# Dense products in spread parts, and in the long tiles scores and exponentials in two halves of two heads

### What does this kernel compute?

```python
def _L0_attn_ref(x, ...):                      # H = 16, hd = 64, L = 32
    qkv = x @ c_attn_w.T + c_attn_b
    q, k, v = heads of jnp.split(qkv, 3, axis=2)
    q_lat = q @ q2l_w.T + q2l_b
    k_lat = k @ kv2l_w.T + kv2l_b
    v_lat = v @ kv2l_w.T + kv2l_b
    q_lat = q_lat * cos + _rotate_half(q_lat) * sin
    k_lat = k_lat * cos + _rotate_half(k_lat) * sin
    q_for_k = q_lat @ wqk_w.T + wqk_b
    att = jnp.einsum('bhql,bhkl->bhqk', q_for_k, k_lat) * L ** (-0.5)
    att = softmax(where(causal, att, -inf))
    y_lat = jnp.einsum('bhqk,bhkl->bhql', att, v_lat)
    y = y_lat @ l2o_w.T + l2o_b
    return merge_heads(y) @ cproj_w.T + cproj_b

def _L0_ffn_ref(x, weight, disha):             # weight 1024 x 1024, disha 64 x 1024
    result = jnp.einsum('bsd,od->bso', x, weight)
    pooled = x.reshape(*x.shape[:-1], 16, 64).sum(axis=-2)
    return result + pooled @ disha

x = x + 0.5 * _L0_ffn_ref(_layernorm(x), ...)
x = x + _L0_attn_ref(_layernorm(x), ...)
x = x + 0.5 * _L0_ffn_ref(_layernorm(x), ...)
```

### What does the change do?

Each unit of F1, QK, V and F2 is laid down in four parts of two matmuls, and each CP in two parts. `_plan` puts the parts one by one into the order by their share of the cost. Only the last part signals, and only the first waits for the bank. In tiles 2 and 3 (`split`), the scores and the exponential of a chunk are laid down as two halves of two heads each, SA and SB: SA waits for the half A exponential of the chunk before, SB for its half B, and some of the fill stands between them. PV still takes all four heads at once. The pace at which the fill is laid out changes a little too (0.98 in place of 0.94 where there is work of a tile behind, the weave of ahead and behind without its factor of 0.9, and up to 4 units of cost where one whole unit stood between the scores and PV of diagonal chunks).

```diff
--- before.py
+++ after.py
@@ -121,17 +121,36 @@
 COST = {"F1": 8, "QK": 8, "V": 8, "F2": 8, "CP": 5, "R": 3, "T2": 4, "T3": 4, "NQ": 1, "NK": 1}
 
 
+PARTS = {"F1": 4, "QK": 4, "V": 4, "F2": 4, "CP": 2}
+
+
+def _split(o):
+
+
+    out = []
+    for k in o:
+        n = PARTS.get(k[0], 1)
+        out += [("part", k, p, n) for p in range(n - 1)] + [k]
+    return out
+
+
+def _share(k):
+
+    u = k[1] if k[0] == "part" else k
+    return COST.get(u[0], 0) / PARTS.get(u[0], 1)
+
+
 def _cost(o):
-    return sum(COST.get(k[0], 0) for k in o)
+    return sum(_share(k) for k in o)
 
 
 def _weave(a, c):
 
-    ta, tc = max(_cost(a), 1), max(_cost(c), 1)
+    ta, tc = max(sum(COST.get(k[0], 0) for k in a), 1), max(sum(COST.get(k[0], 0) for k in c), 1)
     o, da, dc = [], 0, 0
     a, c = list(a), list(c)
     while a or c:
-        if a and (not c or 0.9 * da / ta <= dc / tc):
+        if a and (not c or da / ta <= dc / tc):
             k = a.pop(0)
             da += COST.get(k[0], 0)
         else:
@@ -159,37 +178,42 @@
     nt = seq // T
     ns = bpc * nt
     behind = [k for n in (_behind_of(s, nt, ns) if s >= 0 else []) for k in _behind(n)]
-    fill = _weave(_ahead(s + 1) if s + 1 < ns else [], behind)
+    fill = _split(_weave(_ahead(s + 1) if s + 1 < ns else [], behind))
     if not 0 <= s < ns:
         return fill
     t = s % nt
     n = 4 * t + 4
     wide = [0.85 + 1.71 * (1 - max(0, c - 4 * t) / 4) for c in range(n)] * 4
     total, span = _cost(fill), sum(wide)
-    o = [("S", s, 0)]
+    split = t >= nt // 2
+    o = [("SA", s, 0), ("SB", s, 0)] if split else [("S", s, 0)]
     done, i, past = 0, 0, 0
 
     def take(upto, most):
         nonlocal done, i
-        units = 0
-        while i < len(fill) and units < most and done + COST.get(fill[i][0], 0) / 2 <= upto:
-            done += COST.get(fill[i][0], 0)
-            units += COST.get(fill[i][0], 0) > 0
+        first = done
+        while i < len(fill) and done - first < most and done + _share(fill[i]) / 2 <= upto:
+            done += _share(fill[i])
             o.append(fill[i])
             i += 1
 
-    take(1, 1)
+    take(6, 6)
     for c in range(4 * n):
-        past += wide[c] / 0.94
-        if c + 1 < 4 * n:
+        pace = 0.98 if behind else 0.94
+        if split and c + 1 < 4 * n:
+            o.append(("SA", s, c + 1))
+            take(total * (past + 0.7 * wide[c]) / (span * pace), 999)
+            o.append(("SB", s, c + 1))
+        elif c + 1 < 4 * n:
             o.append(("S", s, c + 1))
+        past += wide[c]
         if c % n >= 4 * t or c % n == 0:
-            take(total * past / span, 1)
+            take(total * past / (span * pace), 4)
         o.append(("PV", s, c))
         if c % n == n - 1:
             o.append(("end", s, c // n))
         if c + 1 < 4 * n:
-            take(total * past / span, 99)
+            take(total * past / (span * pace), 999)
         if c % n == 0 and c > 0:
             o.append(("ymul", s, c // n - 1))
     o += fill[i:]
@@ -318,6 +342,7 @@
         return 4 * (n % NT) + 4
 
     step_of = {k: s for s in range(-1, NS + 1) for k in _plan(s, bpc, seq)}
+    last_s = {k[1]: k for k in plan if k[0] in ("S", "SA", "SB")}
 
...
@@ -493,28 +518,42 @@
             elif k[0] == "F1" and k[2:] == (3, 1) and k[1] + 1 < NS:
                 load_xT(k[1] + 1)
 
+    def parts_of(what):
+
+        return {"S": (0, 4), "SA": (0, 2), "SB": (2, 4)}[what]
+
+    def exp_of(what, n, i):
+
+        half = what == "SA" and ("SA", n, i) in step_of
+        return "act_done", ("expA" if half else "exp", n, i)
+
     def qk_dst(n, m):
         if m < 4:
             return q_sb[:, 2048 * (n % 2) + T * m:2048 * (n % 2) + T * m + T]
         return k_sb[:, 2048 * (n % NKV) + T * (m - 4):2048 * (n % NKV) + T * (m - 4) + T]
 
     def pe_prog(pe):
+        def share(k, p, n):
+
+            return range(8 * p // n, 8 * (p + 1) // n), start_unit(k) if p == 0 else dense(k)
+
         def start_unit(k):
             u = unit_no[k]
             if u >= 2:
                 K.wait_ge(pe, "pe", *emptied(UNITS[u - 2]))
             return dense(k)
 
-        def f1(n, j, h):
-            bk = start_unit(("F1", n, j, h))
+        def f1(n, j, h, p=3, of=4):
+            ds, bk = share(("F1", n, j, h), p, of)
             K.wait_ge(pe, "pe", "xt_in", n)
-            for d in range(8):
+            for d in ds:
                 if n == 0:
                     K.wait_ge(pe, "pe", "dve_done", ("me", d))
                 mm = pe.matmul(bank(bk), xT3[:, d, 128 * j:128 * j + 128],
                                me_w[:, 1024 * d + 512 * h:1024 * d + 512 * h + 512],
                                start=(d == 0), stop=(d == 7))
-            mm.then_inc(*K.up("pe_done", ("F1", n, j, h)))
+            if p == of - 1:
+                mm.then_inc(*K.up("pe_done", ("F1", n, j, h)))
 
...
-        def project(n, j, h):
-            bk = start_unit(("CP", n, j, h))
+            if p == of - 1:
+                mm.then_inc(*K.up("pe_done", ("V", n, j)))
+
+        def project(n, j, h, p=1, of=2):
+            gs, bk = ((0, 1) if p == 0 else (2, 3)), start_unit(("CP", n, j, h)) if p == 0 else dense(("CP", n, j, h))
             K.wait_ge(pe, "pe", "dve_done", ("y", n, 3))
-            pe.matmul(bank(bk), pick[0:64, :], c_eff[:, 512 * h:512 * h + 512], start=True, stop=False)
-            for g in range(4):
+            if p == 0:
+                pe.matmul(bank(bk), pick[0:64, :], c_eff[:, 512 * h:512 * h + 512], start=True, stop=False)
+            for g in gs:
                 mm = pe.matmul(bank(bk), y4[:, n % 3, g, 128 * j:128 * j + 128],
                                cp_w[:, 1024 * g + 512 * h:1024 * g + 512 * h + 512], start=False, stop=(g == 3))
-            mm.then_inc(*K.up("pe_done", ("CP", n, j, h)))
-
...
-        def scores(n, i):
+            if p == of - 1:
+                mm.then_inc(*K.up("pe_done", ("F2", n, j, h)))
+
+        def scores(what, n, i):
             t = n % NT
             g, c = divmod(i, nchunk(n))
             off = max(0, 128 * (c - 4 * t))
@@ -596,14 +640,14 @@
             if i == 0:
                 K.wait_ge(pe, "pe", "act_done", ("ev", "R", n, 7))
             if e > 0:
-                K.wait_ge(pe, "pe", "act_done", ("exp",) + CHUNKS[e - 1])
-            for r in range(4):
+                K.wait_ge(pe, "pe", *exp_of(what, *CHUNKS[e - 1]))
+            for r in range(*parts_of(what)):
                 mm = pe.matmul(PS[:, 512 * r + off:512 * r + 512],
                                k_sb[32 * r:32 * r + 32, 2048 * kt + T * g + 128 * (c % 4):
                                     2048 * kt + T * g + 128 * (c % 4) + 128],
                                q_sb[32 * r:32 * r + 32, 2048 * (n % 2) + T * g + off:2048 * (n % 2) + T * g + T],
                                start=True, stop=True, tile_position=(32 * r, 0))
-            mm.then_inc(*K.up("pe_done", ("S", n, i)))
+            mm.then_inc(*K.up("pe_done", (what, n, i)))
 
...
+        DENSE = {"F1": f1, "QK": qk, "V": value, "F2": f2, "CP": project}
+
...
-            if k[0] == "S":
-                scores(*k[1:])
+            if k[0] in ("S", "SA", "SB"):
+                scores(*k)
             elif k[0] == "PV":
                 values(*k[1:])
+            elif k[0] == "part":
+                DENSE[k[1][0]](*k[1][1:], k[2], k[3])
...
-            elif k[0] == "S" and k[2] > 0:
+            elif k[0] in ("S", "SB") and k[2] > 0:
                 mask(k[1], k[2] - 1)
...
-        def probs(n, i):
+        def probs(what, n, i):
             t = n % NT
             g, c = divmod(i, nchunk(n))
             off = max(0, 128 * (c - 4 * t))
             e = chunk_no[n, i]
-            K.wait_ge(act, "act", "pe_done", ("S", n, i))
+            K.wait_ge(act, "act", "pe_done", (what, n, i))
             if i == 0:
                 K.wait_ge(act, "act", "pool_done", ("bexp", n))
             if e >= 2:
                 K.wait_ge(act, "act", "pe_done", ("PV",) + CHUNKS[e - 2])
             b = 4 * (n % 2) + g
-            act.activation(PT4[:, e % 2, :, off:], PS3[:, 0:4, off:], AF.Exp, bias=bexp[:, b:b + 1]).then_inc(
-                *K.up("act_done", ("exp", n, i)))
+            lo, hi = parts_of(what)
+            act.activation(PT4[:, e % 2, lo:hi, off:], PS3[:, lo:hi, off:], AF.Exp, bias=bexp[:, b:b + 1]).then_inc(
+                *K.up("act_done", ("expA" if what == "SA" else "exp", n, i)))
 
...
             K.wait_ge(act, "act", "pe_done", k)
             if n >= 2:
-                K.wait_ge(act, "act", "pe_done", ("S", n - 2, 4 * nchunk(n - 2) - 1))
+                K.wait_ge(act, "act", "pe_done", last_s[n - 2])
```

More of the change, by code:

```diff
@@ L526, in turn, with qk @@
             mm.then_inc(*K.up("pe_done", (what, n, j)))
-        def qk(n, m):
-            bk = start_unit(("QK", n, m))
+        def qk(n, m, p=3, of=4):
+            ds, bk = share(("QK", n, m), p, of)
             for j in range(4):
@@ L534, in qk @@
```

(41 more changed lines are left out.)

### Where does the old version spend its time?

How to read it: one execution, slowest core, us unless ns; L and a number is a source line. 1 busy time by engine, 2 the same in 40 slices (tenths; PEclk the granted TensorE clock), 3 DMA queues, 4 the chain that set the end, 5 groups by cost and what they waited for, 6 DMA issues and landing times.

```text
span 2321.2 us, 36739 instructions; the slowest of 8 cores (2307.3 to 2321.2 us)
## 1 busy us (share of the span) xinstructions
PE 1816.0 (78%) x13578; PEld 640.3 (28%) x13578; DVE 1170.6 (50%) x2038; ACT 1315.9 (57%) x985; POOL 330.0 (14%) x582
## 2 busy tenths in 40 slices
PE   3577778888877787878877787878887788887776
PEld 1222222223222232323222232223322232222222
DVE  5455545445545645436445655545546544543323
ACT  1324565666754565666664465666674456576762
POOL 0111111111112111111111211111011211010000
PEclk9789989989999898989999899999998999998978
DMA  7574302115022221313113131312313031111111
GB/s 222 145 231 101 84 17 67 53 60 137 28 87 69 73 87 55 83 50 110 56 69 91 51 83 69 91 51 76 98 69 91 33 73 60 55 37 37 55 46 46
DMA packets 65026, 179.63 MB, mean 77 GB/s; under 512 B 5970, under 2 KB 26706, under 8 KB 64852
## 3 DMA queue, kind: packets, MB, share of 16 engines
q1 hardware_dynamic: 47956, 160.50, 20.8%
q0 software_dynamic: 16896, 16.78, 5.2%
HBM read 126.92 MB, written 67.11 MB: 84 GB/s over the span
## 4 chain that ended last, share of the span: by engine, by line
PE 57%; DVE 16%; ACT 16%; issue 9%; DMA 1%; DVEq 0%; SPq 0%; ACTq 0%; POOL 0%; POOLq 0%
ACT PT L988 14%; PE PS L536 10%; PE PS L585 9%; PE PS L514 9%; PE PS L601 7%; PE PS L625 5%; DVE bn L762 5%; PE PS L568 5%; PE PS L577 3%; PE PS L630 3%; DVE w_sb L818 2%; DVE PT L865 2%; DVE ln_sb L780 2%; PE PS L525 2%; PE PS L575 1%
## 5 line engine op out<-in xcount | busy, mean ns | idle before, releaser
L988 ACT ACTIVATE PT<-PS,bexp 128x2048 bf16<-128x2048 f32 (+3 forms) x640 | 1095.1, 1711 | 630.3 <-PE PS L601 629.1
L601 PE MATMUL PS<-q_sb,k_sb 32*128 32x512 bf16 (+3 forms) x2560 | 244.1, 369 | 188.8 <-ACT PT L988 188.1
L625 PE MATMUL PS<-PT,v_sb 128*32 128x512 bf16 (+3 forms) x2560 | 244.6, 371 | 160.0 <-DVE PT L865 152.9
L514 PE MATMUL PS<-me_w,xT_sb 128*128 128x512 bf16 x1024 | 288.7, 432 | 13.5 <-DVE me_w L939 7.4
L536 PE MATMUL PS<-lnT,wqk_w 128*128 128x512 bf16 x1024 | 256.7, 396 | 41.7 <-DVE w_sb L818 12.4
L585 PE MATMUL PS<-me_w,lnT 128*128 128x512 bf16 x1024 | 257.3, 397 | 6.0 <-DVE x_sb L805 3.2
L762 DVE BATCH_NORM_STATS2 bn<-x_sb 128x6 f32<-128x512 f32 x384 | 244.1, 678 | 2.8
L818 DVE SCALAR_TENSOR_TENSOR u_sb<-PS,bqk,cos_sb 128x512 bf16<-128x512 f32 x128 | 96.1, 751 | 295.1 <-PE PS L536 283.5
L630 PE MATMUL PS<-PT,consts_sb 128*32 128x512 bf16 (+3 forms) x2560 | 242.4, 365 | 0.0
L805 DVE SCALAR_TENSOR_TENSOR x_sb<-PS,x_sb 128x512 f32<-128x512 f32 x128 | 88.2, 689 | 222.1 <-PE PS L585 222.1
L460 POOL TENSOR_SCALAR vv<-mv 128x1 f32<-128x1 f32 x192 | 38.1, 199 | 1062.2 <-DVE mv L765 1062.1
(11 more groups left out here) (87 smaller groups left out, 1566.6 us busy)
## 6 DMA issues: line engine op xcount, KB each, us to landing
x_sb<-x SPq DMA_DIRECT2D x64, 512.0 KB, 6.1
x_d<-x_sb SPq DMA_DIRECT2D x64, 512.0 KB, 3.1
x_sb<-x_d SPq DMA_DIRECT2D x64, 512.0 KB, 3.8
out<-x_sb SPq DMA_DIRECT2D x64, 512.0 KB, 2.7
xT_sb<-xT POOLq DMA_DIRECT2D x32, 512.0 KB, 9.3
x_sb<-w_attn SPq DMA_DIRECT2D x24, 512.0 KB, 5.8
x_sb<-ffnT SPq DMA_DIRECT2D x8, 512.0 KB, 16.8
x_sb<-cprojT SPq DMA_DIRECT2D x8, 512.0 KB, 6.6
```

The lines of the kernel that those rows point to most:

```text
L514: mm = pe.matmul(bank(bk), xT3[:, d, 128 * j:128 * j + 128], me_w[:, 1024 * d + 512 * h:1024 * d + 512 * h + 512], start=(d == 0), stop=(d ...
L601: mm = pe.matmul(PS[:, 512 * r + off:512 * r + 512], k_sb[32 * r:32 * r + 32, 2048 * kt + T * g + 128 * (c % 4): 2048 * kt + T * g + 128 * ...
L625: pe.matmul(PS[32 * r:32 * r + 32, 2048 + off:2560], v_sb[:, 2048 * kt + 512 * (c % 4) + 128 * g + 32 * r: 2048 * kt + 512 * (c % 4) + 128 ...
L988: act.activation(PT4[:, e % 2, :, off:], PS3[:, 0:4, off:], AF.Exp, bias=bexp[:, b:b + 1]).then_inc(*K.up("act_done", ("exp", n, i)))
```

### How fast was the old version?

| what | value |
|---|---|
| time, median of 3 runs | 2317.29 us (2314.52 to 2321.45) |
| profiled execution: its own time, span | 2322.75 us, 2321.2 us |
| spans of the cores | 2307.3 to 2321.2 us |
| mean granted TensorE clock of the cores | 0.921 to 0.927 of full speed |
| busy share: TensorE matmul, ScalarE, VectorE, GpSimd | 78%, 57%, 50%, 14% |
| exponentials on ScalarE (L988) | 640, 1095.1 us busy |
| score matmuls (L601) | 2560, 244.1 us busy |
| chain that ended last, by engine | PE 57%, DVE 16%, ACT 16%, issue 9% |

### Did it help?

The kernel now needs 2.0% more time.

The changed kernel takes 1.020 times the time of the kernel before (95% interval 1.016 to 1.024): 2363.6 and 2365.8 us against 2319.37. Two more executions, 2410.9 and 2488.6 us, had a lower granted clock on one or both dies, as some executions of the kernel before have too, and are left out.

What follows compares the result with a forecast made beforehand. The prediction took TensorE to set the pace in chunks with a whole dense unit, and to wait for the exponential in those with little dense work. Sum: 2317 - 143 + 90 - 5 = 2259 us, range 2185 to 2335.

Steps and rivals of the forecast that it cites:

- -143 us of idle time: Tiles 2 and 3: even parts and score halves remove three quarters of TensorE's 190 us idle over 448 chunks.
- +90 of TensorE work: Tiles 2 and 3: two pairs of heads add 0.2 us of TensorE time per chunk, +90 us.
- 0.265 us for a pair of heads: Score groups in tiles 2 and 3: a pair takes at least 0.23 us, estimated 0.265, against 0.33 for four row-tiled matmuls.
- a gain of 5 us from the parts: Short tiles: they gain about 5 us from the parts of the dense units alone.
- 121 us of extra work: ScalarE: two halves of 1.12 us replace 1.97, +0.27 per chunk, 121 us busy; not the limit, little slack.
- the granted clock would fall less often: Whole kernel: the granted clock was expected to fall less often, if anything; no size given.
- The rival that the prediction named: Both engines near 2.5 us per chunk: waits don't shrink, doubled score groups paid in full, about 2400 us; slower 0.21.

### Why was the prediction wrong?

It said 2259 us, 2.5% faster; measured were 2364 to 2366, 2.0% slower.

**The main cause** is one that the prediction did not look at: the place of the causal mask in VectorE's order. The mask is a 0.41 us instruction that PV of every diagonal chunk waits for. The change lays it down at the second half of the next chunk's scores, and so behind whatever VectorE has to do for the dense work that stands between the two halves. In one case the exponential was done at 928.97 us, the mask started at 933.72, and TensorE stood still for 2.60 us and then ran at half clock for more than 12 us. With the mask alone put back ahead of that work, and nothing else touched, the kernel took 2296.2 us: 68 us less, and 1.1% faster than the kernel before in place of 2.0% slower. In tiles 2 and 3 TensorE's waits for the mask went from 61 to 8 us, and the time at half clock (worked out from the granted clock of each tile) from 164 to 106 us. For these tiles the prediction had -143 us of idle time and +90 of TensorE work, together -53; measured was +6, and with the mask put back -57. Most of what is then left of the miss lies in tiles 0 and 1.

**That the wait of the scores for the exponential would go was right; that this was all of the idle time was not.** In the whole kernel that wait fell from 188 to 17 us, in tiles 2 and 3 from 154 to 2. But the prediction put all idle time down to this hand-over. In these tiles 70 us of it was the wait for the mask, which halving the scores does nothing for; the changed kernel still has 61 us of it. With the dense work in parts and scores whole, it is 17. TensorE's idle time in tiles 2 and 3 fell by 145 us (from 262 to 117) where 143 had been forecast, and that the two agree is luck: the forecast took three quarters of 190 us, a figure read from 100 us of one tile 3, where the tiles had 262.

**The price on TensorE was too low.** Forecast were 90 us more, with 0.265 us for a pair of heads. TensorE's busy time in tiles 2 and 3 rose by 151 us (1109 to 1260). A pair takes 0.32 us and four heads took 0.33, so cutting a group in two with other work between costs a whole group again: 0.31 us more in each of 448 chunks, which makes an estimated 139 us. Each cut of the dense work into one more piece costs a further 0.10 to 0.11. The prediction had assumed that a shorter group keeps little of its fixed part. A lower clock is not behind the rise: the busy time in stretches at half clock went from 163 to 148 us. With the two score halves side by side the kernel took 2250.8 us, 45 us less than with the mask put back and the halves apart, so 45 us is what the separation costs, net of what it hides (with the halves side by side it makes no difference at which of them the mask is laid down, so these two kernels differ only in where that dense work stands).

**The sign of the short tiles was wrong.** The prediction gave tiles 0 and 1 a gain of 5 us from the parts; they lost 33 (792 to 825). The new limit of 4 units of cost lets half a dense unit stand between scores and PV of a diagonal chunk where a whole one stood, and so hides 0.86 us less of the wait for exponential and mask. With the limit at 8 these tiles took 781 us and the kernel 2325.0. With whole units and the new pace they took 760, 32 less than before, so about 21 us more belongs to the parts in another way; which one (later ends of the units, or more changes of shape) was not separated. Measured against the kernel before, the limit thus took away a gain that the new pace would have brought: the waits for the mask in tiles 0 and 1 were 83 us before and 72 in the changed kernel, and 40 with the limit at 8. Of the 33 us, 26 are busy time at half clock (93 to 119 us) and 7 are idle time.

**ScalarE was judged rightly.** Forecast were 121 us of extra work, measured 99. With halved exponentials and the score halves side by side ScalarE was busy 61 us longer than with whole exponentials, and the kernel took 2250.8 us against 2258.5. The forecast that the granted clock would fall less often held in tiles 2 and 3 (mean 0.925 before, 0.940 after), but not in tiles 0 and 1 (0.922, 0.915).

**The sum with what was measured.** Against the kernel before, the first 160 us cost 4 us, tiles 0 and 1 33, and tiles 2 and 3 6 (busy +151, idle -145), 43 in all, as the spans say (2364.3 - 2321.2 = 43). Taken one after another, the changes in tiles 2 and 3 read: dense work in parts with the new pace -98; halved exponentials with score halves side by side -8; the halves apart +49; the mask behind the fill +63. The last alone outweighs what was left of the gain. The mask put back and the limit at 8 were not run together, so whether their 68 and 40 us add up is not shown. The rival that the prediction named, that the waits would not shrink and the doubled score groups be paid in full, was half right: the groups were paid in full, but the waits for the exponential went.

### What carries over to other kernels?

When an order is written for all engines at once, moving one engine's instruction moves what hangs on the same mark in the other engines' queues: list them, and keep a short instruction that the busiest engine waits for ahead of the bulk work of its own queue. Splitting a group of small matmuls paid here only with the parts side by side on TensorE, since a part with other work around it cost about as much as the whole (0.32 us against 0.33). And before idle time is booked as a gain, split it by who ends it, over all the tiles that the change touches: only the waits that it addresses can go.

### What did the runs show of the hardware?

- The score group of two heads (two matmuls on different rows of the array) holds TensorE 0.32 us, that of four heads 0.33. A change of the array shape in use costs 0.10 to 0.11 us each time: two dense matmuls before scores 0.54 us, four 0.97, six 1.40, eight 1.83; before other dense ones 0.44, 0.87 and, for eight, 1.74.
- In the changed kernel the granted clock was at 0.50 after a pause of TensorE of 2.60 us (the one above, ending at 934.27) and after one of 2.10 us (ending at 497.29); after another of 2.10 us (ending at 252.19) it stayed at 1.00 for the next 3 us, so the length of a pause alone did not decide it. With the mask put back, the waits for it in tiles 2 and 3 fell by 53 us and the time at half clock by 58 us: its late place was paid twice, as waits and as slower matmuls.
